# Turning the hidden rows of a sorted piece as one two-bank TensorE piece with one copy, in a re-laid order

### Which function is being tuned?

```python
vm = expert_mask(token_type_ids)[..., None]
...
mi = rms_norm(hidden_states, ln_post_attn_w)
v_out = jax.nn.silu(mi @ v_gate) * (mi @ v_up) @ v_down      # width 688
l_out = jax.nn.silu(mi @ l_gate) * (mi @ l_up) @ l_down
hidden_states = hidden_states + jnp.where(vm, v_out, l_out)
```

### What was edited?

The two halves of a piece's silu rows are turned in one TensorE piece of six transposes, once both halves are there, into two adjacent PSUM banks (`pair=True`). One ScalarE copy over both banks takes them out; the VectorE copy of the second half is gone, and `down` waits on the one copy. The scheduler's ranks are new: START and WANTED are shown, and SOONER, left out here, goes from 35 entries to 71. So the order on all engines, and the banks, can differ in every stage.

```diff
-START = {"first": (-35.8, 12.7, 0.4, -48.6), "qkv": (-24.0, -40.8, 90.2, 271.0), "self": (-90.2, -6.3, 28.9, 12.5), "cross": (-22.6, -33.7, 16.5, 28.1), "mlp": (51.5, 70.9, 23.1, -65.9)}
-WANTED = {"product": 144.2, "bias": 63.1, "ones": 84.7, "masks": 212.9, "positions": 99.0, "trig": 165.1, "parts": 308.2, "experts": 0, "rank": 153.2, "turns": 72.2, "ids": 33.2, "rows": 161.1}
+START = {"first": (-56.4, -10.6, 13.5, -65.2), "qkv": (-20.1, -41.2, 94.2, 207.1), "self": (-53.0, -7.0, 18.6, 22.5), "cross": (-22.0, -21.8, 23.7, 35.7), "mlp": (40.9, 41.2, 15.5, -79.0)}
+WANTED = {"product": 134.0, "bias": 54.1, "ones": 78.3, "masks": 240.0, "positions": 154.3, "trig": 168.6, "parts": 345.7, "experts": 0.2, "rank": 124.4, "turns": 147.3, "ids": 4.2, "rows": 134.6}
...
-            piece("up", PE, 2.33, ("miT.out", u), *([("silu", k - TANHS)] if k >= TANHS else []), *([("hT", k - 4)] if k >= 4 else []), j=k, pair=True, at=LOADED["mlp"])
+            piece("up", PE, 2.33, ("miT.out", u), *([("silu", k - TANHS)] if k >= TANHS else []), *([("hT", u - 2)] if u >= 2 else []), j=k, pair=True, at=LOADED["mlp"])
             piece("tanh", ACTE, 0.5, ("up", k), j=k)
             piece("silu", DVE, 1.1, ("tanh", k), j=k, ends=[("up", k, 0), ("up", k, 1)])
-            piece("hT", PE, 0.34, ("silu", k), j=k, take=1)
-            piece(f"hT.out{h}", (ACTE, DVE)[h], (0.5, 0.6)[h], ("hT", k), *([("down", u - 2)] if u >= 2 else []), j=u, ends=[("hT", k, 0)])
-        piece("down", PE, 2.6, ("hT.out0", u), ("hT.out1", u), j=u, take=1)
+        piece("hT", PE, 0.68, ("silu", 2 * u + 1), j=u, pair=True)
+        piece("hT.out", ACTE, 0.9, ("hT", u), *([("down", u - 2)] if u >= 2 else []), j=u, ends=[("hT", u, 0), ("hT", u, 1)])
+        piece("down", PE, 2.6, ("hT.out", u), j=u, take=1)
...
             def hT_out(b, u):
-                wait(done["hT"], 0, 2 * u + 1)
+                wait(done["hT"], 0, u + 1)
                 emptied(wait, u)
-                act.copy(hidden_T(u)[0:FC, 0:3].rearrange("p i k -> p (i k)"), out_of("hT", b, 2 * u)[0:FC, 0:3 * P]).then_inc(done["hT.out0"].sem, 1)
+                out = wide[place["hT", b, u][0] // 2][0:FC].rearrange("p (h k) -> p h k", h=2)[:, :, 0:3 * P]
+                act.copy(hidden_T(u)[0:FC].rearrange("p (h i) k -> p h (i k)", h=2), out).then_inc(done["hT.out"].sem, 1)
...
-            def hT_out(b, u):
-                wait(done["hT"], 0, 2 * u + 2)
-                emptied(wait, u)
-                dve.tensor_copy(hidden_T(u)[0:FC, 3:6].rearrange("p i k -> p (i k)"), out_of("hT", b, 2 * u + 1)[0:FC, 0:3 * P])\
-                    .then_inc(done["hT.out1"].sem, 1)
...
-            def turned_hidden(b, k):
-                u, h = divmod(k, 2)
-                wait(done["silu"], 0, k + 1)
-                out = claim(place["hT", b, k][0], done[f"hT.out{h}"], 0, u + 1)
-                for i in range(3):
-                    at = FC * (3 * h + i)
-                    last = nc.tensor.transpose(out[0:FC, P * i:P * i + P], hidden(u)[:, at:at + FC], ident)
+            def turned_hidden(b, u):
+                wait(done["silu"], 0, 2 * u + 2)
+                out = [claim(k, done["hT.out"], 0, u + 1) for k in place["hT", b, u]]
+                for i in range(NF):
+                    at = P * (i % 3)
+                    last = nc.tensor.transpose(out[i // 3][0:FC, at:at + P], hidden(u)[:, FC * i:FC * i + FC], ident)
                 last.then_inc(done["hT"].sem, 1)
```

More of the change, by code:

```diff
@@ L98 @@
 LANDS = {"gather": 2.8, "ids": 8.0, "rows": 4.0, "store.norm": 3.1}
-START = {"first": (-35.8, 12.7, 0.4, -48.6), "qkv": (-24.0, -40.8, 90.2, 271.0), "self": (-90.2, -6.3, 28.9, 12.5), "cross": (-22.6, -33.7, 16.5, 28.1), "mlp": (51.5, 70.9, 23.1, -65.9)}
-WANTED = {"product": 144.2, "bias": 63.1, "ones": 84.7, "masks": 212.9, "positions": 99.0, "trig": 165.1, "parts": 308.2, "experts": 0, "rank": 153.2, "turns": 72.2, "ids": 33.2, "rows": 161.1}
-SOONER = {"p2s": 6.0, "p1c": 6.0, "hT.out0": 9.0, "unheadc": -13.0, "cctxT.out": -15.0, "nmc": 16.0, "k.out": -17.0, "p1s": -22.0, "cctxT": 24.0, "hT": 25.0, "qk": -35.0, "v.out": -35.0, "nT.out": -38.0, "silu": 39.0, "nT": -44.0, "gate.add": 45.0, "pvs": 46.0, "am": -47.0, "cdense": 49.0, "tanh": -65.0, "sels": 67.0, "pT": 69.0, "ckv": 70.0, "splitc": 74.0, "miT": 75.0, "cdense.out": 76.0, "nms.out": 80.0, "qT": -82.0, "up": 89.0, "unheads": 92.0, "down": 95.0, "norm1": 110.0, "dense": -121.0, "cv.out": -155.0, "turn": 292.0}
+START = {"first": (-56.4, -10.6, 13.5, -65.2), "qkv": (-20.1, -41.2, 94.2, 207.1), "self": (-53.0, -7.0, 18.6, 22.5), "cross": (-22.0, -21.8, 23.7, 35.7), "mlp": (40.9, 41.2, 15.5, -79.0)}
@@ new lines @@
+WANTED = {"product": 134.0, "bias": 54.1, "ones": 78.3, "masks": 240.0, "positions": 154.3, "trig": 168.6, "parts": 345.7, "experts": 0.2, "rank": 124.4, "turns": 147.3, "ids": 4.2, "rows": 134.6}
+SOONER = {"p2s": 6.0, "p1c": 6.0, "hT.out0": 9.0, "unheadc": -15.0, "nmc": 10.0, "p1s": -26.0, "hT": 18.0, "qk": -24.0, "v.out": -24.0, "nT.out": -67.0, "nT": -7.0, "gate.add": -34.0, "pvs": 62.0, "am": 48.0, "cdense": 76.0, "sels": 24.0, "ckv": 70.0, "miT": 72.0, "cdense.out": 114.0, "nms.out": 49.0, "qT": -96.0, "up": 92.0, "unheads": 68.0, "down": 96.0, "dense": -149.0, "cv.out": -156.0, "turn": 306.0, "cctx.out": -25.0, "splits": 67.0, "scale0": 10.0, "square2": -49.0, "maxs": -26.0, "store.norm": -13.0, "exps": 69.0, "hs.out": -18.0, "s0.norm": 8.0, "s0.exp": 31.0, "rstd1": -69.0, "norm2": 0.0, "scatter": -5.0, "s0": 34.0, "rstd3": -45.0, "silu": -34.0, "gate": -11.0, "hT.out": -18.0, "down.out": 40.0, "square3": 59.0, "v": 62.0, "ctxT": 3.0, "am.out": 12.0, "cq": -24.0, "miT.out": -60.0, "maxc": 32.0, "nmc.out": 35.0, "expc": -31.0, "square1": 65.0, "tanh": 40.0, "y.out": 38.0, "y": 11.0, "store": 5.0, "kT": 0.0, "cctxT.out": -5.0, "ciT": -7.0, "cctxT": 4.0, "q.out": 24.0, "k.out": 49.0, "ctxT.out": -4.0, "norm1": -28.0, "ctx.out": 3.0, "norm3": 16.0, "pT.out": 8.0}
@@ L247, in piece @@
     def piece(name, engine, us, *after, j, ends=(), **kw):
-        stage[0] = ("mlp", NEEDS[j // 2 if name in ("up", "tanh", "silu", "hT") else j] - 1)
+        stage[0] = ("mlp", NEEDS[j // 2 if name in ("up", "tanh", "silu") else j] - 1)
         add(name, BATCH, j, engine, us, [a if len(a) == 3 else (a[0], BATCH, a[1]) for a in after], ends=[(e[0], BATCH, e[1], e[2]) for e in ends], **kw)
@@ L493, in build @@
         often = {"qk": NT, "rotate": NT, "turn": NT, "p1s": 3, "maxs": 6, "p2s": 3, "exps": 6, "sels": 6, "pvs": 2, "p1c": 4, "maxc": 8,
-                 "p2c": 4, "expc": 8, "pvc": 2, "ids": 16 * BATCH * NT, **dict.fromkeys(("miT", "miT.out", "hT.out0", "hT.out1", "down", "down.out"), UNITS),
-                 **dict.fromkeys(("up", "tanh", "silu", "hT"), 2 * UNITS)}
+                 "p2c": 4, "expc": 8, "pvc": 2, "ids": 16 * BATCH * NT, **dict.fromkeys(("miT", "miT.out", "hT", "hT.out", "down", "down.out"), UNITS),
+                 **dict.fromkeys(("up", "tanh", "silu"), 2 * UNITS)}
         names = dict.fromkeys(name for e in order for name, _, _ in order[e])
@@ L787, in _ @@
                        "cq.out": cq_out, "cctxT.out": cctxT_out, "tanh": tanh_,
-                       "miT.out": miT_out, "hT.out0": hT_out,
+                       "miT.out": miT_out, "hT.out": hT_out,
                        **{f"square{k}": square(k) for k in range(4)}})
@@ L1032, in silu @@
                 wait(done["tanh"], 0, k + 1)
-                if k >= 4:
-                    wait(done["hT"], 0, k - 3)
+                if u >= 2:
+                    wait(done["hT"], 0, u - 1)
                 dve.scalar_tensor_tensor(part, tanh[:, k % TANHS, :], 1.0, gate, ALU.add, ALU.mult).then_inc(half_silu.sem, 1)
@@ L1052, in _ @@
                       "nT.out": masked("nT"), "ctxT.out": masked("ctxT"),
-                      "experts": experts_, "rank.out": rank_out, "turns": turns, "hT.out1": hT_out, "rotate": rotate,
+                      "experts": experts_, "rank.out": rank_out, "turns": turns, "rotate": rotate,
                       "maxs": maxs, "maxc": maxc, "splits": split(0), "splitc": split(1), "hs.out": heads_out(0), "hc.out": heads_out(1),
@@ L1399, in down @@
                 pe.wait_ge(down_loaded.sem, 16)
-                for h in range(2):
-                    wait(done[f"hT.out{h}"], 0, u + 1)
+                wait(done["hT.out"], 0, u + 1)
                 e = expert_of(u)
```

### What did one profiled run look like?

One profiled execution on the slowest core, in us unless ns is written; L12 is line 12 of the kernel. 1 busy time (PEld: TensorE's weight loads), 2 busy tenths in 40 slices (PEclk: granted clock), 3 DMA queues, 4 the chain that ended last, 5 costly groups with the idle time before them and its releaser, 6 DMA issues.

```text
span 313.8 us, 6434 instructions
## 1 busy us (share of the span) xinstructions
PE 294.8 (94%) x2628; PEld 200.5 (64%) x2628; DVE 178.3 (57%) x328; ACT 122.7 (39%) x249; POOL 76.0 (24%) x104
## 2 busy tenths in 40 slices
PE   7799999999998999999999898999999999999993
PEld 3588844864776556565675464776566667876682
DVE  0569979779146777545857618843872136324431
ACT  2245251320553465175354574368127613122110
POOL 5002488301520533040010034040012111530013
PEclk9899999999999999999999999999999999999999
DMA  7999500100000000000000011012002201220001
GB/s 266 343 398 428 222 1 0 3 2 1 2 2 2 0 3 2 0 2 2 2 0 2 2 37 65 16 57 69 0 17 70 69 17 67 69 83 2 0 3 48
DMA packets 9707, 18.61 MB, mean 59 GB/s; under 512 B 2766, under 2 KB 6351, under 8 KB 9296
## 3 DMA queue, kind: packets, MB, share of 16 engines
q1 hardware_dynamic: 7088, 13.84, 11.6%
q0 software_dynamic: 1408, 3.15, 3.3%
q10 hardware_dynamic: 1184, 1.23, 1.3%
HBM read 15.33 MB, written 3.29 MB: 59 GB/s over the span
## 4 chain that ended last, share of the span: by engine, by line
PE 76%; DVE 8%; ACT 4%; issue 3%; DMA 3%; POOL 3%; SPq 1%; POOLq 0%; DVEq 0%
PE wide L1064 68%; PE wide L1100 3%; ACT probs L733 3%; DMA near<-in_near 3%; DVE mx L924 2%; PE wide L1268 2%; POOL token_at L603 2%; DVE mx L919 2%; PE wide L1395 2%; SPq L529 1%; DVE home L888 1%; PE wide L1219 1%; POOL rstd L595 1%; PE wide L1374 1%; ACT near L748 0%
## 5 line engine op out<-in xcount | busy, mean ns | idle before, releaser
L733 ACT ACTIVATE probs<-wide 128x1024 f32<-128x1024 f32 x56 | 54.6, 1024 | 26.6 <-PE wide L1064 26.6
L924 DVE TENSOR_REDUCE mx<-wide 128x4 f32<-128x1024 f32 x32 | 37.7, 1218 | 12.3 <-PE wide L1064 12.1
L1064 PE MATMUL wide<-qkv,TVL 128*128 128x512 f32 (+1 forms) x128 | 43.4, 488 | 0.4 <-DVE mx L919 0.3
L1064 PE MATMUL wide<-w_up,home 128*128 x128 | 40.2, 456 | 0.9 <-issue 0.7
L1064 PE MATMUL wide<-home,near 32*128 32x256 f32 (+2 forms) x528 | 39.6, 372 | 1.5 <-ACT home L767 0.8
L919 DVE TENSOR_REDUCE mx<-wide 128x4 f32<-128x1024 f32 (+1 forms) x24 | 28.2, 1218 | 18.2 <-PE wide L1064 18.2
L1064 PEld LDWEIGHTS wide<-qkv,TVL 128*128 128x128 f32 x128 | 23.5, 190 | 14.6 <-issue 13.0
L1064 PE MATMUL wide<-near,home 32*128 32x512 f32 (+1 forms) x256 | 31.0, 569 | 0.5 <-ACT near L710 0.4
L1064 PEld LDWEIGHTS wide<-home,near 32*128 32x128 f32 (+1 forms) x528 | 23.4, 185 | 12.6 <-issue 4.5
L1064 PEld LDWEIGHTS wide<-w_up,home 128*128 128x128 f32 x128 | 23.1, 190 | 11.8 <-issue 2.1
L629 POOL TENSOR_SCALAR_AFFINE_SELECT probs<-probs 128x512 f32<-128x512 f32 (+1 forms) x24 | 19.3, 814 | 46.5 <-ACT probs L733 46.5
(11 more groups left out here) (154 smaller groups left out, 417.6 us busy)
## 6 DMA issues: line engine op xcount, KB each, us to landing
w_up<-in_up SPq DMA_DIRECT2D x2, 1380.0 KB, 16.9
near<-in_near SPq DMA_DIRECT2D x4, 384.0 KB, 7.1
qkv<-in_qkv SPq DMA_DIRECT2D x2, 768.0 KB, 13.2
w_down<-in_down SPq DMA_DIRECT2D x1, 1536.0 KB, 22.2
X<-in_x SPq DMA_DIRECT2D x4, 256.0 KB, 11.8
x_rows<-X SPq DMA_DIRECT2D x4, 256.0 KB, 2.4
x_rows<-home SPq DMA_DIRECT2D x4, 256.0 KB, 2.1
norm_w<-in_norm_w SPq DMA_DIRECT2D x1, 512.0 KB, 9.5
```

The costliest lines, as they stand in the source:

```text
L733: act.activation(probs[slot][:], wide[place[scores, b, u // 2][u % 2 * 2] // 2][:], ACT.Exp).then_inc(done[name].sem, 1)
L924: dve.tensor_reduce(mx[:, b, n, 2 * hf:2 * hf + 2, 2 * ip:2 * ip + 2], wide[place["p1c", b, u // 2][u % 2 * 2] // 2][:].rearrange("p (j h ...
L1064: return nc.tensor.matmul(out, lhsT, rhs, start=start, stop=stop, skip_group_check=True, **kw)
```

### How fast was the old version?

| | before |
|---|---|
| median of 3 runs | 316.52 us (316.18 to 316.63) |
| the profiled execution's own time | 315.53 us |
| span of the profiled execution | 313.8 us |
| TensorE (PE) busy in it | 294.8 us (94%) |
| VectorE (DVE) busy | 178.3 us (57%) |
| ScalarE (ACT) busy | 122.7 us (39%) |
| GpSimd (POOL) busy | 76.0 us (24%) |
| mean granted TensorE clock | 0.994 |

### Did it help?

Change in run time: +0.51%.

| | before | after |
|---|---|---|
| median | 316.52 us (7 runs, 315.61 to 316.79) | 318.05 us (7 runs, 317.44 to 318.42) |
| ratio to before | | 1.0051, 95% interval 1.0039 to 1.0064 |
| the profiled execution: own time, span | 315.53, 313.8 us | 317.77, 316.0 us |
| PE, DVE, ACT busy in it | 294.8, 178.3, 122.7 us | 295.6, 173.4, 125.5 us |

The kernel became slower by half a per cent, 1.5 us.

The account below looks back on a forecast made before the run. TensorE, full from 280 to 300 us, was taken to bound the kernel where the change acts; the piece gives about 0 and the re-laid order saves 0.9 us, so 316.52 - 0.9 gives about 315.6 us, range 313.0 to 318.2.

Parts of the forecast that it names:

- The longer chain at the end can hide behind the down products, as it does now: End of the last stage: turning both halves plus one longer copy stays hidden behind earlier pieces' down products, adding no time.
- The re-laid order wins about 0.9 us of scattered waits: TensorE, 100 to 250 us: the new order wins back a tenth to a fifth of 7.11 us idle, about 0.9 us.
- The piece itself is worth about 0: Last stage's sorted pieces: 54 transposes stay at 8.9 us on TensorE, so merging is worth 0, plus or minus 0.3 us.
- the relief of VectorE: Last batch's scores: VectorE, relieved late, frees the score banks a little earlier for pieces running there; no separate size given.
- The sizes on the side engines: Copies of turned pieces: 5.0 us less on VectorE, some 4 us more on ScalarE; neither engine sets the end.
- The strongest way to the other side: Turns wait for adjacent banks between score quads: 0.4 us at five pieces, 2 us, giving 318.5 us; slower by over 0.2%: 0.34.

### Why was the prediction wrong?

**The main cause.** The kernel became 1.5 us slower because the re-laid order draws the down products forward. Only one of another piece is left behind the last up half, and none behind the last piece's turn. So the last product waits for the last turn's ScalarE copy: TensorE idles 1.08 us and then needs 0.26 us more for a product that starts on an empty engine, 1.34 us of the 1.5. With one earlier down product put off until after the last up half, and the last turn right behind it, the changed kernel took 316.40 us, 1.0002 of before (interval 0.9990 to 1.0015), against 318.05 us, 1.0051 of before. Conversely, the kernel before with only its last down products drawn forward, with the copies and banks that go with them, took 317.13 us where the kernel before took 316.36 us in the same session (1.0027), and showed a wait of 0.84 us at the same place. The measured 318.05 us lies just inside the range that was given, 313.0 to 318.2 us, but slower than 316.52 us where 315.6 us was forecast.

**"The longer chain at the end can hide behind the down products, as it does now": the step that failed.** It holds for the old order, in which three down products of 2.59 us stand behind the last turn. In the new order none stands there but the last piece's own, and the chain showed as 1.08 us of idle TensorE. The overlap was carried over to an order that the prediction had not looked at, though the diff said that it was re-laid. The prediction had read that TensorE is full from 280 to 300 us and so that any idle time there counts in full; it did not ask what stands between the last turn and the last product in the new order.

**"The re-laid order wins about 0.9 us of scattered waits": wrong.** From 100 to 250 us TensorE idled 7.11 us before and 7.28 us after; from 32 to 300 us it idled 10.0 us before and 10.1 us after. The waits moved and kept their sum.

**"The piece itself is worth about 0": right in this order.** With the merged turn kept and only the end of the order changed, the changed kernel was as fast as the kernel before (316.40 us). With the two half copies put back into the changed kernel, in the same order and the same banks, it took 318.12 us, against 318.05 us. Two small effects cancel there: the one copy makes the last wait longer (1.1 us against 0.8), but with the VectorE copy back TensorE waits 0.4 us for VectorE among the scores. That is the relief of VectorE that the prediction spoke of. The 54 transposes took as long as before: 0.66 us for six, where three took 0.33 us. (Their busy sum fell from 8.9 to 7.6 us because more of the records overlap; the mean of one stayed at 276 ns.) It is not right in general: in the kernel before, with its order kept and only the turns merged, the time rose by about 2 us (319.22 us against 317.13 us on the same chip).

**The sizes on the side engines.** VectorE lost 4.9 us (178.3 to 173.4), as forecast. For ScalarE's copy twice 478 ns was given as an upper estimate; it measured 799 ns, so that ScalarE's copies grew by 2.9 us (4.3 to 7.2) and not by some 4 us. From 384 to 768 elements in a row it grew by 321 ns, 0.84 ns an element, and the rest of the shorter copy's 478 ns was not paid again. The Trainium skill, "ScalarE: Activation LUTs", in the section "Step-by-step: what each stage is for", gives one element a cycle and lane, 0.833 ns, whatever the function; this trace agrees with 0.84.

**The strongest way to the other side, waits for a pair of banks, named the wrong cause.** Its 318.5 us came near the measured 318.05 us by chance. In the changed kernel the turns waited 0.0 us in all. Such a wait did show when the merged turns were put into the old order, 0.6 us behind a ScalarE copy.

### What carries over to other kernels?

Where one engine is full to the end, keep independent work for it behind the last item of a chain that passes through other engines: here one product of 2.59 us was worth 1.6 us. A change that comes with a new order is two changes. Read the new order's last few items on the busy engine before arguing from the old one, and price the part (a merged piece) in the order that it will stand in, for here it cost nothing that shows in one and about 2 us in the other.

### What did the runs show of the hardware?

An idle stretch of TensorE at the end can cost more than its length. With 1.08 us of idle the granted clock in the changed kernel stayed at 1.00 through the last product:

```profile
306.00:308.20 2.20, 1.12 (x10) 0.86 (x8) 0.42 (x1) 0.80 (x1) 0.49 (x1) 1.00 0.00 0
308.20:311.10 2.90, 2.85 (x12) 2.18 (x12) 0.02 (x1) 0.00 (x0) 0.50 (x1) 1.00 0.11 45
```

When the turns were merged in the kernel before, with its own order kept, a ScalarE copy held back the last tanh and TensorE idled 2.40 us. In that execution the granted clock was 0.50 from 306 to 312 us; the last turn took 1.63 us instead of 0.66 and three products 10.15 us instead of 7.79, so that the 2.40 us cost 5.7 us. These are one case each. The Trainium skill, "TensorE: Matmul & The Clock Gate", in "Part 1: The HAM clock gate", names two levels, 2.4 and 1.2 GHz, and a fall to the lower one after idle time; the 0.50 is that lower level.

An engine that takes its work in a fixed order passes a wait on to whatever stands behind it: in that run the up half that the tanh reads had ended at 300.9 us, and the tanh ran at 304.26 us, behind a copy that waited until 303.5 us for an unrelated down product.
